# Attention values in a fused FFN kernel: the value rows become the loaded operand, two heads share the array in two column halves

## The diff under test

The value product is turned round: the 64 value columns of a head are the loaded operand and the 128 columns of transposed probabilities stream. The even head of a pair writes PSUM partitions 0 to 63, the odd head partitions 64 to 127, with their six products in turn. The output has head dimensions on the partitions and queries on the columns, the form in which `oS` is kept, so `o_rows`, its transposes and the ScalarE copies to `oS` go. The row sums lie along queries on the partitions; their reciprocals are spread to a 128 by 128 tile for each pair (64 equal columns for each head), transposed by TensorE, and carried out of PSUM in the same ScalarE copy as the next pair's even probabilities, which widens from 384 to 512 columns. VectorE then multiplies the value output by that tile, once for each pair. The output projection runs block by block of its contraction instead of in halves. The last division stands in VectorE's round 21; the last one before stood in round 19, ahead of what round 19 splits.

```diff
@@ -34,11 +34,9 @@
 PAGES = T // PAGE + 1
 CAND = B * PAGES
 HEADS = TT * H
-HALVES = 2 * TT
-HH = HEADS // HALVES
 PAIRS, LAST_QUERIES = HEADS // 2, 2
 SM = 4
-TO_T, TO_V = 2, 3
+TO_T = 2
 HT = F // P
 NB = F // QB
 STEP = 2 * D
@@ -51,9 +49,10 @@
 LAG = 3
 
 
-LAST_KEYS, FIRST_OUT = 3, HH + TO_V + 1
+LAST_KEYS = 3
+RECIPROCAL, NORMALISE = 2, 7
 KL_TILES = KQ * (G // 2)
-LAST_ROUND = FIRST_OUT + (HALVES - 1) * HH + 2
+LAST_ROUND = HEADS + NORMALISE - 1
 UP_B_ROUNDS, UP_A_ROUND, DOWN_A_ROUND, DOWN_B_ROUND = [6, 7, 8, 9], 10, 11, 18
 BIAS_STEPS = [8, 10]
 SUM_ROUNDS = [2, 3, 4, 5]
@@ -143,7 +142,8 @@
         steep = sa("steep", [P, KQ * P + KT * P])
         kv_neg = sa("kv_neg", [P, 1])
         sm = [sa(f"sm{i}", [P, KQ * P]) for i in range(SM)]
-        pt = [sa(f"pt{i}", [P, KQ * P]) for i in range(SM)]
+        pt = [sa(f"pt{i}", [P, (KQ + 1 - i % 2) * P]) for i in range(SM)]
+        wide_rden = [sa(f"wide_rden{i}", [P, P]) for i in range(2)]
         least, den, rden = [sa(n, [P, HEADS]) for n in ("least", "den", "rden")]
         turned = sa("turned", [P, TT, H])
         rstd = sa("rstd", [P, KT + TT, H])
@@ -197,7 +197,7 @@
         mid = ExitStack()
         def sm_(name, shape, dt=F32):
             return sb(name, shape, dt, mid)
-        o_rows = [sm_(f"o_rows{i}", [P, HH * HD]) for i in range(HALVES)]
+        last_rden = sm_("last_rden", [P, P])
         oS = sm_("oS", [P, KD, T])
         slots += [weight_slot(j, mid) for j in range(EARLY, SLOTS)]
         wo_raw = sm_("wo_raw", [P, KD, D])
@@ -225,7 +225,7 @@
         kv_neg_ready, before_ready, mask_ready = sem("kv_neg_ready"), sem("before_ready"), sem("mask_ready")
         sc_ready, sc_free, scales_turned, exp_ready, pT_ready, pt_act, pt_dve, pv_ready = [
             sem(n) for n in ("sc_ready", "sc_free", "scales_turned", "exp_ready", "pT_ready", "pt_act", "pt_dve", "pv_ready")]
-        rden_ready, on_ready, oT_ready, o_out = [sem(n) for n in ("rden_ready", "on_ready", "oT_ready", "o_out")]
+        inverse, rden_ready, on_ready, last_turned, last_out = [sem(n) for n in ("inverse", "rden_ready", "on_ready", "last_turned", "last_out")]
         op_ready, x1h, x1l = [sem(n) for n in ("op_ready", "x1h", "x1l")]
         lora_h, lora_l, u_ready, uh, ul = [sem(n) for n in ("lora_h", "lora_l", "u_ready", "uh", "ul")]
         full, high, low_up, low_dn = sem("full"), sem("high"), sem("low_up"), sem("low_dn")
@@ -238,16 +238,22 @@
         q_bank, xgT_bank, kv_bank, cand_bank = banks[0:2], banks[2:4], banks[4:8], banks[7]
         qT_bank, kT_bank = (banks[0], banks[7]), (banks[4], banks[2], banks[3], banks[7])
         sc_bank, pt_bank, o_bank = banks[0:4], banks[4:6], banks[6:8]
-        op_bank, u_bank = (banks[0], banks[1], banks[6], banks[4]), banks[5]
+        op_bank, u_bank = (banks[0], banks[1], banks[2], banks[4]), banks[5]
         up_bank, acc_bank, v_bank = (banks[3], banks[2], banks[0]), (banks[6], banks[1]), banks[7]
 
         INT, FULL, LOW, HIGH = range(4)
 
         last_rows, low_rows, bias_rows = slice(2 * LR, 4 * LR), slice(4 * LR, 6 * LR), slice(6 * LR, P)
 
-        def turned_out(i):
-
-            return o_bank[i % 2][:, 2 * P:4 * P]
+        past = slice(KQ * P, KQ * P + P)
+
+        def pair_of(pair):
+
+            return pair // KD, pair % KD
+
+        def turned_den(pair):
+
+            return pt[2 * (pair + 1) % SM][:, past] if pair < PAIRS - 1 else last_rden[:]
 
         def head(n):
 
@@ -569,14 +575,14 @@
             def transposed_out(n):
                 act.wait_ge(pT_ready, n + 1)
                 if n >= SM:
-                    act.wait_ge(pv_ready, n - SM + 1)
-                nc.scalar.activation(pt[n % SM][:], pt_bank[n % 2][:, 0:KQ * P], ACT.Copy).then_inc(pt_act, 1)
-
-            def o_copy(i):
-                t, half = i // 2, i % 2
-                act.wait_ge(oT_ready, i + 1)
-                nc.scalar.activation(oS[:, 2 * half:2 * half + 2, t * P:t * P + P], turned_out(i).rearrange("p (c q) -> p c q", c=2),
-                                     ACT.Copy).then_inc(o_out, 1)
+                    act.wait_ge(pv_ready, n // 2 - 1)
+                    act.wait_ge(on_ready, n // 2 - 2)
+                width = (KQ + 1) * P if n else KQ * P
+                nc.scalar.activation(pt[n % SM][:, 0:width], pt_bank[0][:, 0:width], ACT.Copy).then_inc(pt_act, 1)
+
+            def last_den_out():
+                act.wait_ge(last_turned, 1)
+                nc.scalar.activation(last_rden[:], pt_bank[1][:, past], ACT.Copy).then_inc(last_out, 1)
 
             def weight_high(j, half):
                 act.wait_ge(full, 2 * j + half + 1)
@@ -586,8 +592,8 @@
                 n = i - TO_T
                 if 0 <= n < HEADS and n % 2 == 0:
                     transposed_out(n)
-                if i > FIRST_OUT and (i - FIRST_OUT - 1) % HH == 0:
-                    o_copy((i - FIRST_OUT - 1) // HH)
+                if i == HEADS + TO_T:
+                    last_den_out()
                 if i < HEADS:
                     exp(i)
                 if i == LAST_KEYS:
@@ -909,17 +915,21 @@
             def transposed_out(n):
                 dve.wait_ge(pT_ready, n + 1)
                 if n >= SM:
-                    dve.wait_ge(pv_ready, n - SM + 1)
-                nc.vector.tensor_copy(pt[n % SM][:], pt_bank[n % 2][:, 0:KQ * P]).then_inc(pt_dve, 1)
-
-            def normalise(i):
-                at = slice(i * HH, i * HH + HH)
+                    dve.wait_ge(pv_ready, n // 2 - 1)
+                nc.vector.tensor_copy(pt[n % SM][:], pt_bank[1][:, 0:KQ * P]).then_inc(pt_dve, 1)
+
+            def invert(pair):
+                at = slice(2 * pair, 2 * pair + 2)
                 dve.wait_ge(exp_ready, at.stop)
-                nc.vector.reciprocal(rden[:, at], den[:, at]).then_inc(rden_ready, 1)
-                dve.wait_ge(rden_ready, i + 1)
-                dve.wait_ge(pv_ready, at.stop)
-                nc.vector.tensor_tensor(o_rows[i][:].rearrange("p (h d) -> p h d", h=HH), o_bank[i % 2][:, 0:HH * HD].rearrange("p (h d) -> p h d", h=HH),
-                                        rden[:, at].unsqueeze(2).to_broadcast([P, HH, HD]), ALU.mult).then_inc(on_ready, 1)
+                nc.vector.reciprocal(rden[:, at], den[:, at]).then_inc(inverse, 1)
+                dve.wait_ge(inverse, pair + 1)
+                nc.vector.tensor_copy(wide_rden[pair % 2][:].rearrange("p (e d) -> p e d", e=2), rden[:, at].unsqueeze(2).to_broadcast([P, 2, HD])).then_inc(rden_ready, 1)
+
+            def normalise(pair):
+                t, c = pair_of(pair)
+                dve.wait_ge(pv_ready, pair + 1)
+                dve.wait_ge(*((pt_act, pair + 2) if pair < PAIRS - 1 else (last_out, 1)))
+                nc.vector.tensor_tensor(oS[:, c, t * P:t * P + P], o_bank[pair % 2][:, 0:P], turned_den(pair), ALU.mult).then_inc(on_ready, 1)
 
             def dequantise(j, half):
                 if half == 0:
@@ -945,8 +955,10 @@
                 n = i - TO_T
                 if 0 <= n < HEADS and n % 2 == 1:
                     transposed_out(n)
-                if i >= FIRST_OUT - 1 and (i - FIRST_OUT + 1) % HH == 0 and i < FIRST_OUT - 1 + HALVES * HH:
-                    normalise((i - FIRST_OUT + 1) // HH)
+                if i >= RECIPROCAL and i % 2 == 0 and i < RECIPROCAL + HEADS:
+                    invert((i - RECIPROCAL) // 2)
+                if i >= NORMALISE and i % 2 == 1:
+                    normalise((i - NORMALISE) // 2)
                 if i < TT:
                     keep_old_values(i)
                 if i == LAST_KEYS - 2:
@@ -1127,49 +1139,53 @@
                     pe.wait_ge(pt_act if n % 2 == 0 else pt_dve, n // 2)
                 for k in range(KQ):
                     mm = nc.tensor.transpose(pt_bank[n % 2][:, k * P:k * P + P], sm[n % SM][:, k * P:k * P + P], ident)
+                if n % 2 == 0 and n > 0:
+
+                    mm = turn_den(n // 2 - 1, pt_bank[0])
                 mm.then_inc(pT_ready, 1)
 
-            def values(n):
-                t, g, _, _ = head(n)
-                pe.wait_ge(pt_act if n % 2 == 0 else pt_dve, n // 2 + 1)
-                i = n // HH
-                if n % HH == 0 and i >= 2:
-                    pe.wait_ge(o_out, i - 1)
-                if n == 0:
+            def turn_den(pair, bank):
+                pe.wait_ge(rden_ready, pair + 1)
+                return nc.tensor.transpose(bank[:, past], wide_rden[pair % 2][:], ident)
+
+            def values(pair):
+                t, _ = pair_of(pair)
+                pe.wait_ge(pt_act, pair + 1)
+                pe.wait_ge(pt_dve, pair + 1)
+                if pair == 0:
                     pe.wait_ge(values_ready, TT)
                     pe.wait_ge(row_out, KQ)
-                if n == HH:
+                if pair == 1:
 
                     pe.wait_ge(kl, KL_TILES + 1)
                     pe.wait_ge(ql, TT)
```

(56 more changed lines are left out.)

## The program it belongs to

```python
scores = jnp.einsum('bghtd,bgsd->bghts', qg, k_all) * SCALE
scores = jnp.where(allowed[:, None, None, :, :], scores, -jnp.inf)
p = jax.nn.softmax(scores, axis=-1)
o = jnp.einsum('bghts,bgsd->bghtd', p, v_all).reshape(Bx, H, Tx, HD)
o = o.transpose(0, 2, 1, 3).reshape(Bx, Tx, H * HD)
return jnp.einsum('bto,do->btd', o, Wo)
...
y1 = x1 @ w_up + b_up + x1 @ w_up_lora_a @ w_up_lora_b
x2 = jax.nn.relu(y1)
y2 = x2 @ w_down + b_down + x2 @ w_down_lora_a @ w_down_lora_b
```

## Where the time went without the edit

| | us |
|---|---|
| median of the timed runs | 126.41 (125.93 to 127.99, 3 runs) |
| span of the profiled execution, slowest core | 125.2 (its cores: 123.1 to 125.2) |

### Profiler output for the unedited kernel

The page is one execution under the profiler, slowest core; times in us unless marked ns, Lnnn a source line. Parts: engine busy times, 40 slices in busy tenths (PEclk is TensorE's granted clock), DMA queues, the critical chain, the costliest instruction groups (busy, mean ns, idle before and its releaser), DMA issues.

```text
span 125.2 us, 2243 instructions; the slowest of 8 cores (123.1 to 125.2 us)
## 1 busy us (share of the span) xinstructions
PE 117.6 (94%) x752; PEld 100.1 (80%) x752; DVE 104.2 (83%) x237; ACT 68.0 (54%) x199; POOL 61.8 (49%) x67
## 2 busy tenths in 40 slices
PE   6976899997999999999999999999999999999990
PEld 6972356885688888887988999999999999988870
DVE  1799169899989766999999779999999999999032
ACT  4010069999677889997954656444444244442000
POOL 3303780589999319992484351333333946531000
PEclk9999999999999999999999999999999999999999
DMA  3979996469989600798940000545454500000004
GB/s 72 120 112 390 378 215 171 147 130 308 299 279 356 258 5 0 254 292 275 349 181 3 0 0 5 161 165 171 169 160 169 161 22 0 0 0 5 0 0 168
DMA packets 5915, 18.63 MB, mean 149 GB/s; under 512 B 688, under 2 KB 1328, under 8 KB 5520
## 3 DMA queue, kind: packets, MB, share of 16 engines
q1 hardware_dynamic: 5136, 16.69, 43.3%
q0 software_dynamic: 480, 1.57, 4.8%
q10 hardware_dynamic: 288, 0.22, 0.7%
HBM read 17.96 MB, written 0.52 MB: 148 GB/s over the span
## 4 chain that ended last, share of the span: by engine, by line
PE 69%; DMA 8%; DVE 7%; POOL 5%; issue 4%; ACT 2%; SPq 1%; DVEq 0%; POOLq 0%
PE bank L1002 47%; DMA wq_raw<-wq 8%; PE bank L1147 4%; PE bank L1029 4%; PE bank L1129 3%; PE bank L1019 3%; PE bank L1117 3%; POOL rstd L365 2%; DVE sm L906 2%; PE bank L1213 2%; POOL km L372 1%; POOL rope_S L399 1%; DVE xgTL L746 1%; PE bank L1070 1%; DVE pt L913 1%
## 5 line engine op out<-in xcount | busy, mean ns | idle before, releaser
L441 POOL TENSOR_TENSOR low<-full,high 128x512 fp32r<-128x512 f32 x16 | 21.0, 1314 | 30.0 <-ACT high L583 30.0
L583 ACT ACTIVATE high<-full 128x512 fp32r<-128x512 f32 x32 | 19.7, 632 | 22.4 <-DVE full L935 22.4
L940 DVE TENSOR_TENSOR low<-full,high 128x512 fp32r<-128x512 f32 x16 | 23.9, 1494 | 0.0
L1002 PE MATMUL bank<-x1H,high 128*128 128x256 f32 x64 | 18.4, 287 | 0.0
L1002 PE MATMUL bank<-x1H,low 128*128 128x256 f32 x64 | 18.0, 281 | 0.0
L1002 PE MATMUL bank<-x1L,high 128*128 128x256 f32 x64 | 17.9, 280 | 0.0
L935 DVE SCALAR_TENSOR_TENSOR full<-int,s_up 128x512 f32<-128x512 int32 x16 | 16.5, 1028 | 0.0
L1002 PEld LDWEIGHTS bank<-x1H,high 128*128 128x128 f32 x64 | 12.1, 188 | 1.0 <-POOL low L441 0.5
L1002 PE MATMUL bank<-high,x2H 128*128 128x512 f32 x32 | 12.6, 395 | 0.0
L1002 PE MATMUL bank<-high,x2L 128*128 128x512 f32 x32 | 12.6, 394 | 0.0
L935 DVE SCALAR_TENSOR_TENSOR full<-int,s_dn 128x512 f32<-128x512 int32 x16 | 12.6, 787 | 0.0
(11 more groups left out here) (175 smaller groups left out, 281.3 us busy)
## 6 DMA issues: line engine op xcount, KB each, us to landing
int<-w_steps SPq DMA_DIRECT2D x16, 512.0 KB, 8.8
wkv_raw<-wkv SPq DMA_DIRECT2D x2, 512.0 KB, 10.4
upB_raw<-up_b SPq DMA_DIRECT2D x1, 1024.0 KB, 8.6
s_up<-s_up_in SPq DMA_DIRECT2D x1, 1024.0 KB, 12.0
wo_raw<-wo SPq DMA_DIRECT2D x1, 1024.0 KB, 6.4
xT_raw<-xT SPq DMA_DIRECT2D x2, 256.0 KB, 7.4
wq_raw<-wq SPq DMA_DIRECT2D x2, 256.0 KB, 9.5
wq_raw<-wq SPq DMA_DIRECT2D x1, 512.0 KB, 11.1
```

What stands on the lines that cost most here:

```text
L441: nc.gpsimd.tensor_tensor(low_w, full_w, high_w.bitcast(F32), ALU.subtract).then_inc(low_up, 1)
L583: nc.scalar.activation(half_of(slots[j % SLOTS][HIGH], half), half_of(slots[j % SLOTS][FULL], half), ACT.Copy).then_inc(high, 1)
L940: nc.vector.tensor_tensor(low_w, full_w, high_w.bitcast(F32), ALU.subtract).then_inc(low_dn, 1)
L1002: mm = nc.tensor.matmul(dst, w, m, start=(first and i == 0), stop=(last and i == len(pairs) - 1))
```

## Measured

Slower: a run takes 1.5% more time than it did.

The changed kernel takes 128.47 us (128.31 to 130.97, 4 runs) against 126.41 us (125.93 to 127.99, 4 runs); the ratio is 1.015, with a 95% interval of 1.0098 to 1.0202. It is slower, by 1.0 to 2.0%. One of the four runs after, 130.97 us, was disturbed on several cores, and the ratio leaves such runs out.

What follows compares the result with a forecast made beforehand. VectorE bounds attention between 49 and 59 us; the first feed-forward product comes 2.0 us later and the TensorE-bound rest only shifts. 126.4 + 2.0 - 0.5 = 127.9 us, between 126.2 and 129.4 us.

Steps and rivals of the forecast that it cites:

- VectorE's new work in rounds that VectorE bounds: Attention on VectorE: 5.6 us instead of 2.4; of 3.2 us more, 1.0 before 48.4 us, 2.2 in the stretch it bounds.
- TensorE's gain: Attention's value records: a pair's twelve take 0.7 us instead of 1.24, about 4 us in all, hidden where VectorE sets pace.
- rounds ahead of 49 us that end sooner: Attention before 49 us: shorter TensorE work ends rounds sooner, 0.5 us taken off the total.
- the spread was priced without GpSimd: Each of eight pairs on VectorE: a spread of 128 columns at 0.25 us, an estimate scaled from the earlier rows.
- the last division, behind the splits, would uncover the last quarter of the output projection: After attention: division ends at 69.8 us, four 0.43 us products follow; first feed-forward product at about 71.5 instead of 69.50 us.
- The rival that the prediction gave: Rounds to 49 us follow TensorE, 1.6 us saved passes on, VectorE's unpacking moves ahead: 125.0 us; no separate chance given.

## Afterwards

### Why the prediction came near the time, and where its sum was wrong

The prediction was 127.9 us (126.2 to 129.4), slower by 1.5 us; measured were 128.47 us and a ratio of 1.015. The sum came near in part by luck: up to the first feed-forward product it put the loss at 1.5 us where a core whose clock stayed up lost 1.07 us, and it had nothing for the clock of the slowest core.

**The main cause, as forecast: VectorE's new work in rounds that VectorE bounds.** For each pair of heads the row sums' reciprocals must be taken (0.16 us), spread to 128 columns (0.23 us at best) and multiplied onto the output (0.28 us); before, four reciprocals and four divisions did for all. With the reciprocals and spreads of seven of eight pairs left out, everything else as in the change, the kernel took 126.29 us, ratio 0.993 to the kernel before, against 1.015 with them. With only the reciprocals and spreads added to the old kernel, the last score operation of attention came 1.70 us later on every core, cores whose clock stayed up took 1.4 or 2.3 us longer up to the first feed-forward product, and the kernel took 132.96 us. In the change VectorE was busy 2.97 of the 3.00 us from 56 to 59 us.

**TensorE's gain, as forecast: real and hidden.** The prediction gave the twelve value records of a pair 0.7 us instead of 1.24. The chain of waits shows 0.81 us. A record of 256 columns takes 0.216 us (24 of them 5.18 us in the chain before), so by an estimate scaled from it twelve of 128 columns would need about 1.3 us if the two column halves did not overlap. The Trainium skill, "TensorEngine Tiling (Array Packing)", section "Performance Considerations", names the swap of the operands with two column halves for a streamed side of 64 columns. Its section "Theoretical Speedup" puts such a dimension at up to twice the speed; this trace shows 1.5 times for the pair (1.24 to 0.81 us). Of 3.4 us for eight pairs only 0.40 us reached the end, behind the last score operation. The prediction took off 0.5 us for rounds ahead of 49 us that end sooner; the last score operation ahead of 48 us came only 0.2 us sooner (47.44 against 47.67 us on core 0). The rest became waiting: from 41 to 70 us TensorE of core 0 waited 2.6 us for exponentials, and 0.3 us before.

**The step that missed a term: the spread was priced without GpSimd.** The forecast was 0.25 us each. Alone it is 0.23 us, but the six of core 0 between an early score operation (40.64 us) and the last one (58.55 us) took 3.39 us, 2.0 us more. One of them began at 54.27 us and took 1.69 us by its row; the operation behind it began at 55.88 us, as a split of GpSimd ended (54.03 + 1.84 = 55.87 us). When that split was made to start behind the spread, the spread took 0.23 us on every core. The Trainium skill, "SBUF — State Buffer", section "SBUF: two separate sides", states a pair of ports that VectorE and GpSimd lock exclusively for a whole instruction, for a VectorE operation in a two-port mode or with two inputs in SBUF (the latter against a GpSimd operation that reads SBUF); whichever begins first gets it. By that rule, the trace agrees: the copy in SBUF is held, and so are the unpackings, which read two SBUF tiles; the divisions, which read one operand from PSUM, took 0.28 us wherever they stood, and so did the score operations their 0.61 us.

This term nearly cancelled, for a reason that the prediction didn't have: the three unpackings of feed-forward weights between the same two score operations were held before (1.52, 1.11 and 1.33 us) and are less so in the change (0.77, 0.76 and 0.68 us), 1.75 us back. Net, the rounds up to the last score grew by 1.47 us, where the prediction had 1.7 (2.2 less 0.5): 1.66 us more from about 47.5 us on, less 0.2 us ahead of it.

**The step that was wrong: the last division, behind the splits, would uncover the last quarter of the output projection.** The prediction took 1.11, 1.75 and 1.75 us for the two splits of feed-forward weights and the unpacking ahead of it as their own durations, let them start 2.05 us later than before, and had the division end at 69.8 us, which is about 68.8 us on core 0 (its first feed-forward product stood 1.05 us sooner than on the core that the prediction read). Those durations held waiting too, as the change shows: there, on core 0, the three started only 1.0 us later (63.09 against 62.07 us) and took 1.55, 0.68 and 0.68 us, 2.91 us instead of 4.61 us, so the last division ran from 65.77 to 66.05 us. TensorE reached the last quarter only after 16 of the 24 records that began at 64.38 us in the chain, at about 64.38 + 16 x 0.224 = 68.0 us, so it had 1.9 us in hand and never waited. On a core that kept its clock the feed-forward network starts 1.07 us later behind the early score operation (28.84 against 27.77 us), not 1.5 us as in the sum.

**What filled the gap: the slowest core.** The metric is that of eight cores. In the first trace of the change, cores 1 and 4 were the slowest, at 126.7 us, and both lost their clock. Windows of core 4 (after the stretch and its length: busy us and records of PE, PEld, DVE, ACT and POOL, then granted clock, DMA share, GB/s):

```profile
56.00:58.00 2.00, 0.87 (x6) 0.45 (x5) 2.00 (x6) 0.93 (x3) 0.38 (x1) 1.00 0.92 262
58.00:60.00 2.00, 1.55 (x18) 1.14 (x17) 1.97 (x8) 1.38 (x4) 0.00 (x0) 0.94 0.94 252
60.00:62.00 2.00, 2.00 (x13) 1.40 (x12) 1.83 (x7) 1.78 (x5) 0.17 (x1) 0.50 0.99 346
```

Before, the same core in the same place:

```profile
56.00:58.00 2.00, 1.68 (x17) 1.54 (x16) 2.00 (x6) 1.28 (x5) 0.09 (x1) 1.00 0.98 281
58.00:60.00 2.00, 2.00 (x19) 2.00 (x20) 1.78 (x6) 1.96 (x5) 0.36 (x1) 1.00 0.98 266
60.00:62.00 2.00, 2.00 (x18) 1.95 (x18) 1.85 (x4) 1.73 (x5) 1.59 (x2) 1.00 0.95 342
```

TensorE is idle for 1.58 of 4 us where it was idle for 0.32, and then runs at the lower of its levels. The stretch from last score to feed-forward takes 11.92 us on this core against 10.93 us on those that kept their clock: 1.0 us. That loss is shown in the trace of these cores. In the runs in which no core lost its clock, the change took 127.86 us (two runs), 1.5 us above the 126.36 us of such runs before (14). The measured 2.06 us is 0.6 us more; every run behind the 128.47 us had a core with a lowered clock. The 1.5 us agrees with the 1.4 us between the median spans of the cores that kept their clock, 124.0 and 125.4 us. Between 1.1 us by the traces' marks and these 1.4 to 1.5 us a few tenths stay open; the cores reach the early score operation at times that differ by over 1 us from core to core.

That the change makes the clock fall more often isn't shown. A core lost its clock in 6 of 8 runs of the changed kernel and in 12 of 26 runs of the kernel before, which then took 127.61 to 128.78 us. In one trace, with seven spreads left out, it fell at 10 to 12 us, far from attention. Filling TensorE's waits with products that nobody reads lowered the median only from 128.16 to 127.82 us, within the intervals.

The rival that the prediction gave, 125.0 us because the rounds up to 49 us would follow TensorE, did not come about: of TensorE's gain only 0.2 us showed in those rounds.

### What to carry to other kernels

Price an operation by the engine that the stretch waits for: a form that takes a third off TensorE's records is a loss if it asks a full VectorE for 0.67 us a pair where it had 0.30. Before adding durations from a trace, look for instances of one line that differ (0.68 and 1.75 us); the long ones may be holding times that move to whatever stands there after the change. With eight cores and the slowest as the metric, idle time of TensorE just ahead of a stretch that it bounds can be paid for twice.

### What the runs showed of the hardware

- A copy from SBUF to SBUF on VectorE, 0.23 us alone, took up to 1.69 us: it ended with the GpSimd operation that had begun ahead of it. In the old kernel with spreads added, one spread began within 0.01 us of a GpSimd operation on seven cores; it took 1.35 us on five of them and 0.23 us on two. A reciprocal, which reads one SBUF tile, was not held in six instances beside the same GpSimd work.
- A reciprocal costs 0.159 us for 2 columns, 0.164 us for 4 and 0.948 us for 128, 6.3 ns a column; a multiplication of 128 columns takes 0.28 us.
- In the old kernel with spreads added, TensorE was idle for about 1.5 of the 4 us from 56 to 60 us on every core. It was then granted 0.50 of its clock on cores 3, 5 and 7, for 10 us on core 7, and kept 1.00 on cores 0, 1, 2, 4 and 6.
- The twelve records of six products into two column halves took 0.81 us where the same number of records of 128 loaded and 64 streamed columns took 1.24 us.
